# Sandwich layer on one Trainium2 core: V in two slots with shared ones, six projection products in every attention step, weight chunks loaded two ahead, FFN down products that lag across batches

## What was changed

Four things change.

- V gets two slots (`b % 2`), and the 16 columns of ones lie between two heads' V and serve both. The bias rows lie in `y` now, which makes room.
- The table of side products is written anew: every one of the 32 steps has six products. V's parts 0 and 1 go to steps 21 to 24, which had none, Q and K part 1 one step later, V part 3 to steps 31 and 0. VectorE's takes move with them, and the wait for the old V is gone.
- Two tiles hold raw chunks; a chunk is loaded as soon as the store of the chunk two before it is issued. `MAGIC_AT` now waits for the chunk before to be finished, since `w_magic` is one tile. In steps of ScalarE, `contexts_even` stands ahead of `turned_high`.
- In the FFN the down products lag by two steps in all batches, on over the batch's end. The 16 transposes of the next input stand together after f = 9; the next gate products wait for `x_low` of the half that they write. The transposed input has two slots, VectorE takes the sums after f = 1 of the next batch, and the work on rows moves by one or two steps f.

```diff
-    v_one = sb("v_one", [P, T, NH, 2 * D])
+    v_one = sb("v_around_ones", [P, 2, T, NH // 2, 3, D])
...
-    side_steps = {0: ("v", 3, 0, 4), 1: ("q", 2, 0, 2), 2: ("q", 2, 2, 4), 3: ("k", 2, 0, 2), 4: ("k", 2, 2, 4),
+    side_steps = {0: ("v", 3, 2, 4), 1: ("q", 2, 0, 2), 2: ("q", 2, 2, 4), 3: ("k", 2, 0, 2), 4: ("k", 2, 2, 4),
...
-                  28: ("v", 0, 0, 2), 29: ("v", 0, 2, 4), 30: ("v", 1, 0, 4), 31: ("v", 2, 0, 4)}
+                  21: ("v", 0, 0, 2), 22: ("v", 0, 2, 4), 23: ("v", 1, 0, 2), 24: ("v", 1, 2, 4),
...
+                  29: ("v", 2, 0, 2), 30: ("v", 2, 2, 4), 31: ("v", 3, 0, 2)}
...
+        load_raw(0)
+        load_raw(1)
...
-                j = job_at(RAW_AT, b, n)
-                if j is not None:
-                    if j:
-                        sp.wait_ge(quant, j)
-                    sp.dma_start(w_raw, jobs[j][0]).then_inc(raw_in, 16)
                 j = job_at(STORE_AT, b, n)
                 if j is not None:
                     sp.wait_ge(quant, j + 1)
                     sp.dma_start(jobs[j][1], w_out).then_inc(quant_out, 16)
+                    if j + 2 < len(jobs):
+                        load_raw(j + 2)
...
+                if n % 8 == 4:
+                    contexts_even(b, n // 8)
                 if XT0 <= n < XT0 + T and not last:
                     turned_high(b + 1, n - XT0)
...
-                if n > 0 or i == T - 1:
-
-                    dve.wait_ge(pv_done, PV0 + n * STEPS + i - T + 1)
...
-                    dve.wait_ge(raw_in, (j + 1) * 16)
-                    dve.tensor_scalar(w_magic.bitcast(I32), w_raw.bitcast(I32), 0x7F800000, None, ALU.bitwise_and).then_inc(power, 1)
+                    dve.wait_ge(raw_in[j % 2], (j // 2 + 1) * 16)
+                    if j:
+                        dve.wait_ge(quant, j)
+                    dve.tensor_scalar(w_magic.bitcast(I32), w_raws[j % 2].bitcast(I32), 0x7F800000, None, ALU.bitwise_and).then_inc(power, 1)
...
-            if not last:
-                take(b + 1, ("v", 2))
             denominators_odd(b, O - 1)
...
-                mm = pe.matmul(cps[32 * j:32 * j + 32, :], v_one[:, c, GH * g + j, :],
+                pair = slice(g % 2, g % 2 + 2)
+                mm = pe.matmul(cps[32 * j:32 * j + 32, :], v_one[:, b % 2, c, g // 2 * GH + j, pair, :].rearrange("p e d -> p (e d)"),
...
+    TURN = F - 2
...
-            if b < B - 1:
-                x_high(b + 1)
+                if f == TURN - 1 and b < B - 1:
+                    x_high(b + 1)
...
+                if f == TURN - 1 and b < B - 1:
+                    x_low(b + 1)
+                if not first and f == 1:
+                    take_down(b - 1)
...
-            elif f >= 2:
+            if f >= TURN and b < B - 1:
+                pe.wait_ge(xTl, b * KC + 2 * (f - TURN) + 2)
+            elif k >= 2:
                 pe.wait_ge(fused, k - 1)
...
-                if first and f >= 2:
-                    down(b, f - 2, first)
-                if not first and 0 < f < F - 1:
-                    down(b, f - 1, first)
-
-            if b < B - 1:
-                transposes(b + 1, 0)
-            down(b, F - 2, first)
-            if b < B - 1:
-                transposes(b + 1, 1)
-            down(b, F - 1, first)
+                k = b * F + f - 2
+                if k >= 0:
+                    down(k // F, k % F, k < F)
+                if f == TURN - 1 and b < B - 1:
+                    transposes(b + 1, 0)
+                    transposes(b + 1, 1)
...
+        down(B - 1, F - 2, False)
+        down(B - 1, F - 1, False)
```

More of the change, by code:

```diff
@@ L95, in ffn_tiles @@
     f.ds_rows = sb("down_scale_rows", [P, H])
+    f.norms = {n: {k: sb(f"{k}_{n}_ffn", s) for k, s in (("stats", [P, T, 6]), ("mean", [P, T]), ("spread", [P, 3, T]),
+                                                         ("varpe", [P, T]), ("rstd", [P, T]))} for n in ("in", "out")}
     f.down_in = sb("down_rounded_in", [P, F, H], F16)
     f.x_rows = sb("x_rows_ffn", [P, T, H])
+    f.xT_h = sb("xT_high_ffn", [P, 2, KC, S], F16)
+    f.xT_l = sb("xT_low_ffn", [P, 2, KC, S], F16)
     f.x_res = sb("x_residual_ffn", [P, T, H])
     f.y = sb("y_ffn", [P, T, H])
-    f.xT_h = sb("xT_high_ffn", [P, KC, S], F16)
-    f.xT_l = sb("xT_low_ffn", [P, KC, S], F16)
     f.gate = sb("gate", [P, 2, S])
@@ L292, in attention_pass @@
                   17: ("q", 0, 0, 2), 18: ("q", 0, 2, 4), 19: ("k", 0, 0, 2), 20: ("k", 0, 2, 4),
[2 rows of a table removed]
[3 rows of a table added]
     NEXT = 17
     side_ends = {n: (what, i) for n, (what, i, _, last) in side_steps.items() if last == KC}
[L297 to L298 removed]
+    in_turn = [i for n, i in sorted(side_ends.items()) if n < NEXT and n]
+    before_turn = [i for n, i in sorted(side_ends.items()) if n >= NEXT] + [side_ends[0]]
+    side_order = [(i, 0) for i in ahead + [side_ends[0]]] + [(i, 0) for i in in_turn if i[0] != "o"]
+    side_order += [(i, n) for n in range(1, B) for i in before_turn + in_turn]
     side_at = {e: p for p, e in enumerate(side_order)}
@@ L310, in side_step @@
         what, i, lo, hi = side_steps.get(n, (None, 0, 0, 0))
-        later = b + of_next((what, i), n)
+        later = b + of_next(n)
+        if b == 0 and n == 0:
+            lo = 0
         return (what, i, lo, hi, later) if ((what, i), later) in side_at else (None, 0, 0, 0, 0)
@@ L316, in side_end, with of_next @@
         item = side_ends.get(n)
-        return (item, b + of_next(item, n)) if item and (item, b + of_next(item, n)) in side_at else None
-    def of_next(item, n):
-        return 1 if item in ahead and n >= NEXT else 0
+        return (item, b + of_next(n)) if item and (item, b + of_next(n)) in side_at else None
+    def of_next(n):
+        return 1 if n >= NEXT else 0
     def filled(n, g):
@@ L342, in attention_pass @@
     jobs += [(down_w[f * P:f * P + P, :], down_d[f * P:f * P + P, :]) for f in range(I // P)]
-    raw_in = sem("w_raw_in")
+    raw_in = [sem(f"w_raw_in{i}") for i in range(2)]
     power = sem("w_power_ready")
@@ L1222, in batch @@
                         shared.last_residual(t)
-                if not first and f == 2:
+                if not first and f == 4:
                     inverse_std("out", b - 1)
-                if f == 7 and b < B - 1:
+                if f == 6 and b < B - 1:
                     inverse_std("in", b + 1)
```

56 lines of the change are left out of this document (27 added, 29 removed), and 2 rows, old and new, of the table side_steps.

## What the kernel has to compute

```python
def layernorm(x): return (x - mean(x)) / sqrt(var(x) + 1e-5)

def attn(x):                       # 32 heads of 16
    q, k, v = (split_heads(x @ W + b) for W, b in ((Wq, bq), (Wk, bk), (Wv, bv)))
    probs = softmax(q @ k.T / 4.0)
    return merge_heads(probs @ v) @ Wo + bo

def quantized_matmul(x, w, scale): return (x @ w.astype(float8_e4m3fn)) * scale

def ffn(x):
    return quantized_matmul(silu(quantized_matmul(x, gate_w, gs)) * quantized_matmul(x, up_w, us), down_w, ds)

x = x + layernorm(attn(layernorm(x)))
x = x + layernorm(ffn(layernorm(x)))
```

## The kernel as it stood

| what | value |
|---|---|
| time, median of 3 runs | 1727.8 us (1726.58 to 1728.24) |
| the profiled execution's own time | 1726.27 us |
| its span, first to last instruction | 1724.5 us |
| PE, DVE, ACT, POOL busy | 1584.0, 1192.2, 907.9, 600.8 us (92, 69, 53, 35%) |
| attention turns 1 to 6, start to start | 137.8 to 140.4 us |
| an FFN batch | 65.41 us |

### Profiler output for the unedited kernel

One profiled execution on the slowest core, in us unless ns is written; L12 is line 12 of the kernel. 1 busy time (PEld: TensorE's weight loads), 2 busy tenths in 40 slices (PEclk: granted clock), 3 DMA queues, 4 the chain that ended last, 5 costly groups with the idle time before them and its releaser, 6 DMA issues.

```text
span 1724.5 us, 22880 instructions
## 1 busy us (share of the span) xinstructions
PE 1584.0 (92%) x8266; PEld 734.5 (43%) x8266; DVE 1192.2 (69%) x2200; ACT 907.9 (53%) x1624; POOL 600.8 (35%) x504
## 2 busy tenths in 40 slices
PE   4898999999999989999989999979999999999996
PEld 3433433334344333333333433314555555555553
DVE  6688888888878978888888887863354254354343
ACT  3177677666857757757766675663222222222221
POOL 4124343533632642533453362143422222222221
PEclk9799999999999999999999999969999999999998
DMA  3312122221312312212221121420121021021110
GB/s 116 86 50 69 41 58 58 83 58 42 102 32 66 99 38 58 88 50 63 64 82 50 38 84 50 141 77 25 37 74 56 19 74 49 25 73 50 49 49 25
DMA packets 81740, 105.63 MB, mean 61 GB/s; under 512 B 16214, under 2 KB 46934, under 8 KB 81624
## 3 DMA queue, kind: packets, MB, share of 16 engines
q1 hardware_dynamic: 81628, 104.17, 20.2%
HBM read 52.71 MB, written 21.50 MB: 43 GB/s over the span
## 4 chain that ended last, share of the span: by engine, by line
PE 63%; DVE 21%; ACT 7%; issue 5%; DMA 3%; SPq 1%; POOL 1%; POOLq 0%; ACTq 0%; DVEq 0%
PE ring L1357 19%; PE side L996 14%; PE down_sums L1371 10%; DVE maxima L827 9%; PE contexts L1070 8%; PE scores L1058 6%; PE maxima_scores L1035 4%; ACT probs L733 3%; DVE channel_shift_bits L964 1%; DVE channel_shift_bits L962 1%; DVE denominators L852 1%; DVE y L818 1%; DVE ctx_raw L857 1%; DVE qkT L811 1%; ACT qkT L660 1%
## 5 line engine op out<-in xcount | busy, mean ns | idle before, releaser
L827 DVE TENSOR_REDUCE maxima<-maxima_scores 128x1 f32<-128x512 f32 x1024 | 655.5, 680 | 106.1 <-PE maxima_scores L1035 102.3
L733 ACT ACTIVATE probs<-scores 128x512 f32<-128x512 f32 x1024 | 550.2, 602 | 301.4 <-PE scores L1058 300.1
L1035 PE MATMUL maxima_scores<-k_stack,q_stack 64*128 64x512 f16 x1024 | 338.8, 388 | 53.2 <-DVE maxima L827 53.0
L1058 PE MATMUL scores<-q_stack,k_stack 64*128 64x512 f16 x1024 | 326.7, 389 | 19.1 <-ACT probs L733 13.2
L1070 PE MATMUL contexts<-probs,v_one 128*32 128x512 f32 x2048 | 277.5, 614 | 17.7 <-ACT denominators L677 12.8
L1314 DVE SCALAR_TENSOR_TENSOR fuse<-ring,up_scale,gate 128x512 f32<-128x512 f32 x96 | 72.0, 750 | 289.2 <-PE ring L1357 280.5
L1228 POOL TENSOR_TENSOR fuse_low<-fuse,fuse_high 128x512 fp32r<-128x512 f32 x96 | 122.9, 1281 | 381.1 <-ACT fuse_high L1250 381.1
L1058 PEld LDWEIGHTS scores<-q_stack,k_stack 64*128 64x128 f16 x1024 | 67.0, 94 | 338.5 <-ACT probs L733 190.0
L1371 PE MATMUL down_sums<-down_q,fuse_high 128*128 128x512 f32 x384 | 166.7, 434 | 1.8 <-POOL fuse_low L1228 1.0
L1250 ACT CAST fuse_high<-fuse 128x512 fp32r<-128x512 f32 x96 | 59.6, 621 | 203.8 <-DVE fuse L1314 162.8
L1246 ACT ACTIVATE gate<-ring,gate_scale 128x512 f32<-128x512 f32 x96 | 66.0, 687 | 176.7 <-PE ring L1357 176.7
(11 more groups left out here) (196 smaller groups left out, 2431.1 us busy)
## 6 DMA issues: line engine op xcount, KB each, us to landing
q_stack<-qkT SPq DMA_DIRECT2D x192, 64.0 KB, 2.0
k_stack<-qkT SPq DMA_DIRECT2D x192, 64.0 KB, 2.0
x_rows<-in_L_attn_hidden_states SPq DMA_DIRECT2D x8, 1024.0 KB, 5.6
x_residual<-in_L_attn_hidden_states SPq DMA_DIRECT2D x32, 256.0 KB, 2.9
middle_rows<-y SPq DMA_DIRECT2D x32, 256.0 KB, 3.3
x_rows_ffn<-middle_rows SPq DMA_DIRECT2D x8, 1024.0 KB, 5.7
x_residual_ffn<-middle_rows SPq DMA_DIRECT2D x8, 1024.0 KB, 7.9
out_rows<-y_ffn SPq DMA_DIRECT2D x32, 256.0 KB, 2.2
```

Of the source, the lines that this page charges most:

```text
L733: act.activation(probs[:, n % 2, j, :], work[(b * (GH * STEPS) + GH * n + j) % RING][:], ACT.Exp, scale=float(D) ** -0.5).then_inc(p_full, 1)
L827: dve.tensor_reduce(maxima[:, g % 2, at:at + 1], bank[:], AX.X, ALU.max).then_inc(rot_free, 1)
L1035: mm = pe.matmul(bank[:], q_st[half, s, qc * P:qc * P + P], k_st[half, s, :], start=True, stop=True)
L1058: mm = pe.matmul(work[i % RING][:], k_st[half, s, c * P:c * P + P], q_st[half, s, :], start=True, stop=True)
```

## On the chip

Faster: a run takes 0.66% less time than it did.

The changed kernel takes 1714.83 us in the median of 3 runs (1714.72 to 1717.31); its time stands to that of before as 0.9934, with a 95% interval of 0.9914 to 0.9953. The profiled execution has a span of 1712.9 us against 1724.5, so 11.6 less.

What follows compares the result with a forecast made beforehand. TensorE's queue was taken to set the time, with VectorE's work in a step above it. The terms -12.3 - 4.8 + 0 + 9.1 - 0.8 = -8.8 gave 1717.5 us, or 1719.0 from the median; range 1695 to 1735.

Steps and rivals of the forecast that it cites:

- Turn ends: Steps 21 to 0 at seven attention turn ends: 50.51 us against 52.26, -1.75 each, -12.3 in all.
- like steps: Attention steps 21 to 0 are each put at the time of the step that now does the like, such as 21 as 5.
- Step 28: Attention step behind a pair: 4.47 us, the middle; 3.83 or 5.11 if VectorE and GpSimd lock their ports exclusively.
- one rival on the clock: FFN's new stall makes the clock fall at seven batches: 7 x 1.44 = +10, 1729 us; chance 0.07.
- Raw chunks: Loaded two ahead, they end VectorE's waits for them, on the path at step 3: -4.8 us, bounds -4.8 and 0.
- ScalarE's order: `contexts_even` ahead of `turned_high` in step 12: 0, since the next step would stand anyway; bounds -12.8 and +3.8 us.
- The FFN's turn: At FFN batch ends TensorE stands 1.30 us for down products, `fuse_high`, `x_high`, `x_low`: seven times, +9.1 us.
- Ends: Last down products cover most of TensorE's 1.00 us wait for `fuse_low`: -0.8; the start's longer memset: 0.
- side bank: Rival: odd steps' first products wait for VectorE's takes at turn ends: 1738 us, 1753 at the bound; chance 0.12.
- TensorE's floor: Rival: steps 21 to 30 at the turn's end all run at 3.67 us: 1689 us; chance 0.14.

Runs made afterwards that it cites:

- experiment 1: Kernel before with only the new table of side products, VectorE's takes and V's two slots: 1709.5 us (0.9904).
- Experiment 8: Changed kernel, but step 0 makes the third `maxima_scores` product seven times over, behind the fourth `scores`: 1706.3 us (0.9891).
- experiment 3: Kernel before with only the FFN's part: down products two steps behind over the batch's end, transposes together: 1734.0 us (1.0038).
- Experiment 10: Changed kernel with first transposes ahead of down products and step 0's side products ahead of its last `maxima_scores`, but ScalarE's old order: 1693.5 us.
- experiment 6: Changed kernel with the first eight transposes ahead of f = 7's down products and their `x_high` ahead of `fuse_high`: 1708.25 us (0.9889).
- experiment 5: Changed kernel with the FFN of the kernel before: 1709.05 us (0.989).
- experiment 11: Changed kernel, first transposes ahead of down products, step 0's side products ahead of its last `maxima_scores`, VectorE's pairs of steps 2 and 22 one earlier: 1707.8 us (0.9893).

## Looking back

### Why the prediction was right, and where its sizes were off

The direction, the mechanism and the main term held. Against the profiled execution the sum was -8.8 and came to -11.6, from errors of both signs: the turn's end and the last turn gave more than forecast, the clock took some of it back. That they so nearly cancel is luck.

- **Turn ends: -12.3 forecast.** At full clock the stretch is 45.10 (706.98 to 752.08) and 4.86 (step 0 in experiment 1), so 49.96 where 50.51 was forecast; that is -2.30 each, -16.1. Step by step the like steps were good to 0.2 in 21, 22, 24, 26, 27, 28, 30, 31 and 0. The failing estimates are 25 and 29 (3.76 both, where 4.09 and 4.20 were forecast), too dear, and 23 (5.09 for 4.77), too cheap. In 25 and 29 TensorE doesn't stand at all. For 29 the like step, 5, was badly chosen: as the timeline of step 5 and of step 29 (last row) shows, in 5 ScalarE's scaling of a weight chunk, L753, stands ahead of its reading of K, L668, and in 29 it doesn't. Why 25 is shorter than 9 stays open. In 23 the two instructions of the pair take 1.22 and 1.39, near the dearest of the earlier trace rows.

```profile
639.51 0.65 ACT L753 ACTIVATE channel_shift_bits<-channel_shift 128x512 f32<-128x512 f32 x1
...
640.02 0.71 ACT L668 ACTIVATE qkT<-side,bias_qk 128x512 f16<-128x512 f32 x1
...
740.10 0.69 ACT L668 ACTIVATE qkT<-side,bias_qk 128x512 f16<-128x512 f32 x1 [0.44 <-PE side L1001]
```

- **Step 28** came to 4.54, near the middle of 4.47. The prediction had also set two values for an exclusive pair of ports, 3.83 and 5.11; here neither is right.
- **The clock at the turn's start is the step that failed.** The sum has no term for it, so it left the four falls as they were, without a reason; its one rival on the clock looked at the FFN. There are seven, and the fall in turn 1's step 24 is gone, so two more at some 1.5: +3. The gain at the turn ends hides it. Experiment 8 shows the cause, a stand of 1.7 us in step 0 that the change left as it was. Why the same stand brought a fall at two (experiment 3), four, five or seven of seven turn starts in different kernels stays open.
- **Raw chunks: -4.8.** By the steps 3.8 alone and 3.4 beside the table, with medians 5.9 and 8.3 apart; step 3 is where it was put, and the pair waits for no DMA any more.
- **ScalarE's order: 0.** Right, and for the reason given: TensorE's wait for the denominators falls from 12.8 us in 15 times to 3.5 in 8 (the row below), and step 13 stays at 5.67, since the stand only moves: 1.40 us ahead of `contexts` become 0.65 ahead of a `maxima_scores` tile and 0.27 ahead of the side products, both for VectorE. Experiment 10 shows the same without a fall at a turn's start.

```profile
  ACT denominators L685: 3.5, 8
```

- **The FFN's turn: +9.1.** Right in the chain, a little too dear: counted from the first down product (1216.72) the gate products start after 4.79, where 4.82 was forecast. Too small was TensorE's own work: f = 9 without the stall takes 7.06 (experiment 6), not 5.31 + 2 x 0.79 = 6.89. So the stall is 1.00 instead of 1.30, and a batch grows by 1.01 to 1.05, some +7.2. The clock stays at 1.00 in the batch, so that rival falls.
- **Ends: -0.8.** The tail shows it: before the last down products 0.32 are left of 1.00, as the row here against the earlier trace rows; the memset is 5.21 us long, and no start was measurably later for it: the ten kernels with it begin their first turn at 74.6 to 78.2, the four without at 76.1 to 77.5.

```profile
1696.79 0.50 PE L1385 MATMUL down_sums<-down_q,fuse_high 128*128 128x512 f32 x1 [0.32 <-POOL fuse_low L1235]
```

- **The last turn** is 1.5 shorter, which no part explains: its step 24 took 7.81 before and 5.66 after. The twelve casts of VectorE in it took 6.25 us before and 4.11 after; why is open. With the change both values of the step occur (7.80 in experiment 5), so it is hardly the change's.

Of the rivals, that of the side bank did not come: the odd steps' first product waits 0.27 us in step 23 at most. TensorE's floor came for steps 22, 24, 25, 29 and 30, not for 21, 23 and 28.

### What to carry to other kernels

A table that levels work over steps pays where TensorE stood, and the like steps of the same turn tell how much, if what stands in front of them on the other engines is compared as well, not only the work itself. Measure the parts one at a time: here one part gained 16 us, another lost 8, and the sum looked like a small success. And look at what TensorE has waiting behind a blocked instruction: six products moved ahead of one that waits gave more than the whole change did.

### What was not expected of the hardware

- A stand of TensorE of 1.42 us with 0.31 shortly before (step 0) is followed, at all seven turn starts of the changed kernel, by a granted clock of half, 1.2 GHz, in the next products, and filling just this stand with repeated products keeps 2.4 GHz: 1.54 us less in each turn for more work. The length of the stand alone doesn't decide it: the same stand brought no fall at three of seven turn starts before, and in experiment 11 a stand of 1.73 us in step 22 brought none in any turn.
- At the start GpSimd's memset runs from 5.98 to 11.19. Beside it, VectorE's small operations L50 to L52 take 0.15 to 0.17 each, but L54 and L55 behind it take 2.48 and 2.40 and end at 11.22, where in the kernel before they took 0.18 and 0.16. In all fourteen traces L54 ends 0.02 to 0.03 after the memset, at 9.51 or 9.52 with the shorter one and at 11.22 with the longer. So the longer memset holds VectorE for 1.7 us more, though it cost nothing measurable here:

```profile
8.74 2.48 DVE L54 TENSOR_SCALAR mean_in<-spread_in 128x4 f32<-128x4 f32 x1
8.82 2.40 DVE L55 TENSOR_TENSOR varpe_in<-spread_in 128x4 f32<-128x4 f32 x1
```
